# TensorE's program after a branch, written once for each side of it

**Profile.** The page is one execution under the profiler, slowest core; times in us unless marked ns, Lnnn a source line. Parts: engine busy times, 40 slices in busy tenths (PEclk is TensorE's granted clock), DMA queues, the critical chain, the costliest instruction groups (busy, mean ns, idle before and its releaser), DMA issues.

```text
span 227.9 us, 2676 instructions; the slowest of 8 cores (224.3 to 227.9 us)
## 1 busy us (share of the span) xinstructions
PE 207.2 (91%) x1004; PEld 123.3 (54%) x1004; DVE 144.5 (63%) x218; ACT 107.9 (47%) x106; POOL 63.0 (28%) x41
## 2 busy tenths in 40 slices
PE   0289999999999999999998997999999999797992
PEld 0258877544444444444443443588888797474441
DVE  0067865918867547677629777953785452499762
ACT  2457665395494963973943385300400320195610
POOL 0299992040545505505502100000001001007000
PEclk9999999999999999999999999999999999999999
DMA  4899999129999992182191000000002003068995
GB/s 72 286 302 347 348 316 320 55 35 350 275 319 308 339 312 95 26 276 112 29 342 46 23 3 0 0 0 3 0 0 91 2 3 109 4 216 208 193 283 211
DMA packets 11538, 35.68 MB, mean 157 GB/s; under 512 B 1792, under 2 KB 2304, under 8 KB 11520
## 3 DMA queue, kind: packets, MB, share of 16 engines
q1 hardware_dynamic: 9504, 30.54, 40.7%
q0 software_dynamic: 1440, 4.79, 9.5%
q10 hardware_dynamic: 576, 0.11, 0.5%
HBM read 33.07 MB, written 2.36 MB: 155 GB/s over the span
## 4 chain that ended last, share of the span: by engine, by line
PE 68%; DVE 12%; DMA 7%; ACT 4%; issue 3%; SPq 3%; DVEq 0%; ACTq 0%
PE h_ps L527 31%; DMA w_land<-in_W 7%; PE h_ps L529 7%; PE h_ps L659 7%; PE h_ps L791 4%; PE side L506 4%; DVE tok_max L1047 3%; DVE weight_q L1314 2%; PE h_ps L727 2%; PE side L511 2%; DVE h_own L1300 2%; SPq L352 1%; ACT x_hi L827 1%; PE h_ps L546 1%; DVE q L1302 1%
## 5 line engine op out<-in xcount | busy, mean ns | idle before, releaser
L527 PE MATMUL h_ps<-w,x 128*128 128x512 f16 x384 | 86.7, 379 | 0.3 <-DVE tok_max L1047 0.3
L527 PEld LDWEIGHTS h_ps<-w,x 128*128 128x128 f16 x384 | 37.0, 98 | 45.6 <-issue 1.1
L1047 DVE TENSOR_REDUCE tok_max<-h_ps 128x1 f32<-128x1024 f32 x29 | 34.9, 1220 | 22.4 <-PE h_ps L546 19.3
L529 PE MATMUL h_ps<-w_hi,x_hi 128*128 128x512 f32 x112 | 29.2, 407 | 10.6 <-ACT w_hi L858 10.0
L835 ACT ACTIVATE sq<-x 128x2048 bf16<-128x2048 f16 x12 | 22.9, 1906 | 24.8 <-DVE sq_sum L1053 24.8
L529 PEld LDWEIGHTS h_ps<-w_hi,x_hi 128*128 128x128 f32 x112 | 21.5, 195 | 16.3 <-issue 11.9
L412 POOL TENSOR_SCALAR w<-w_land 128x1024 f16<-128x1024 f32 x8 | 23.0, 2898 | 9.2 <-DMA w_land<-in_W 9.2
L827 ACT ACTIVATE x<-x_land 128x1024 f16<-128x1024 f32 x24 | 24.0, 1046 | 2.5 <-DMA x_land<-in_x_t 2.4
L434 POOL DMA_INDIRECT b_packed<-b_rows,packed_rows x10 | 10.3, 1025 | 47.3 <-PE h_ps L546 41.1
L1052 DVE TENSOR_TENSOR sq<-sq 128x1024 bf16<-128x1024 bf16 x16 | 17.3, 1078 | 5.3 <-ACT sq L835 5.3
L444 POOL TENSOR_TENSOR w_sq_sum<-w_sq_sum,w_sq 128x1152 bf16<-128x1152 bf16 x7 | 16.9, 2407 | 2.9 <-ACT w_sq L841 2.8
(11 more groups left out here) (195 smaller groups left out, 271.1 us busy)
## 6 DMA issues: line engine op xcount, KB each, us to landing
x_land<-in_x_t SPq DMA_DIRECT2D x31, 512.0 KB, 7.4
weight_f<-in_weight SPq DMA_DIRECT2D x8, 512.0 KB, 14.2
w_land<-in_W SPq DMA_DIRECT2D x7, 512.0 KB, 14.2
res<-in_bias SPq DMA_DIRECT2D x4, 512.0 KB, 8.1
res<-in_x_rows POOLq DMA_DIRECT2D x4, 512.0 KB, 9.3
out<-res SPq DMA_DIRECT2D x7, 256.0 KB, 4.5
x_land<-in_x_t SPq DMA_DIRECT2D x2, 256.0 KB, 7.4
w_land<-in_W SPq DMA_DIRECT2D x2, 256.0 KB, 8.2
```

Source lines behind the costliest of these rows:

```text
L527: nc.tensor.matmul(ps[:, hs], x_16[:, c % 2, k, tok(j)], w_16[:, k, hs], start=k == 0, stop=False)
L529: nc.tensor.matmul(ps[:, hs], x_hi[:, k, tok(j)], w_hi[:, k, hs], start=k == 0, stop=False)
L1047: nc.vector.tensor_reduce(tok_max[:, n:n + 1], h, AX.X, ALU.max, apply_absolute_value=True).then_inc(screened, 1)
```

**Old kernel.**

| what | value |
|---|---|
| time, median of 3 runs | 230.12 us (230.07 to 258.41) |
| time of the profiled execution | 230.05 us |
| span of the slowest core (core 2) | 227.9 us, cores 224.3 to 227.9 |
| TensorE (PE) busy | 207.2 us, 91% |
| VectorE (DVE) busy | 144.5 us, 63% |
| ScalarE (ACT) busy | 107.9 us, 47% |
| GpSimd (POOL) busy | 63.0 us, 28% |
| instruction queues' bytes (q8, q14) | 0.18 MB and 0.06 MB |
| granted TensorE clock, core 2 | 1.000 |

**Task.**

```python
# x [32,128,1024] f32, W, weight [1024,1024], A [8,16,1024], Bm [8,1024,16], scalings [8], adapter index per sequence
H     = einsum('btd,od->bto', x, W)
delta = einsum('btr,bor->bto', einsum('btd,brd->btr', x, A[idx]), Bm[idx]) * scalings[idx]
h     = H + delta
# FP8 quantise and dequantise, round to float8_e4m3fn, range 448 * 0.8
amax_h, amax_w = max|h|, max|weight|                      # amax_h is over ALL tokens
x_scale = amax_h / (448 * 0.8);  w_scale = max(amax_h, amax_w) / (448 * 0.8)
out = x + einsum('bsd,od->bso', qdq(h, x_scale), qdq(weight, w_scale)) + bias
```

**Modification.**

`with pe.If(many == 1): general path` followed by the rest of the program becomes `with pe.If(many == 0): rest()`, and then `with pe.If(many == 1): general path; rest()`. The rest stands twice in TensorE's program. For `many == 0` the rest follows the branch directly, and the general path with its own copy lies behind it. The matmuls that run, their order and their waits are the same, and the other engines' programs are not touched.

```diff
             many = pe.value_load(flag[0:1, 0:1], min_val=0, max_val=1)
+            def rest():
+                corr(PATH_AT, VALUE_AT)
+                pe.wait_ge(cand_value_ready, 1)
+                turn_column(cand_value[:, 0:1], side[0:1, HALF + P:HALF + 2 * P], cand_value_turned)
+                corr(VALUE_AT, SPREAD_AT)
+                pe.wait_ge(amax_ready, 1)
+                nc.tensor.matmul(side[:, HALF + 2 * P:HALF + 2 * P + 2], ones[0:1, :], amax_row[0:1, :],
+                                 start=True, stop=True).then_inc(amax_spread, 1)
+                corr(SPREAD_AT, FIRST_Q_AT)
...
+                turn_q(0)
+                corr(FIRST_Q_AT, LAST_AT)
+                pe.wait_ge(wide_ready, 1)
+                is_wide = pe.value_load(wide[0:1, 0:1], min_val=0, max_val=1)
+                with pe.If(is_wide == 0):
+                    products2(weight_q8, cast_ready)
+                with pe.If(is_wide == 1):
+                    products2(weight_q, wide_ready_at)
+
+            with pe.If(many == 0):
+                rest()
             with pe.If(many == 1):
 
                 pe.wait_ge(cand_h_ready, len(CAND_PARTS))
...
                 turn_column(all_col[:, 0:1], side[0:1, HALF:HALF + P], every_col_turned)
                 pe.wait_ge(every_col_ready, 2)
-
-            corr(PATH_AT, VALUE_AT)
-            pe.wait_ge(cand_value_ready, 1)
-            turn_column(cand_value[:, 0:1], side[0:1, HALF + P:HALF + 2 * P], cand_value_turned)
...
-            with pe.If(is_wide == 0):
-                products2(weight_q8, cast_ready)
-            with pe.If(is_wide == 1):
-                products2(weight_q, wide_ready_at)
+                rest()
```

More of the change, by code:

```diff
@@ L746, in _, with turn_q, products2, cast_ready @@
             many = pe.value_load(flag[0:1, 0:1], min_val=0, max_val=1)
+            def rest():
[7 more added lines that the diff above has]
+                corr(SPREAD_AT, FIRST_Q_AT)
+                def turn_q(j):
+                    pe.wait_ge(quantised, j + 1)
+                    if j:
+                        pe.wait_ge(q_t_ready, j)
+                    for k in range(KT):
+                        last = nc.tensor.matmul(side[:, cols(k)], q[:, j, cols(k)], ident_bf[:, :],
+                                                start=True, stop=True)
+                    last.then_inc(q_turned, 1)
+                def products2(weights, ready):
+                    for j in range(PER_CHUNK):
+                        pe.wait_ge(q_t_ready, j + 1)
+                        if j == 0:
+                            pe.wait_ge(cand_h_ready, len(CAND_PARTS))
+                        elif j == 1:
+                            pe.wait_ge(corrected, 1)
+                        elif j < HBUFS:
+                            pe.wait_ge(magic_ready, PER_CHUNK)
+                        else:
+                            pe.wait_ge(out_ready, 2 * (j - HBUFS + 1))
+                        for n, part, ps in out_parts(j):
+                            for k in range(KT):
+                                if j == 0 and n == 0:
+                                    ready(k)
+                                last = nc.tensor.matmul(ps, q_t[:, j, k, :], weights[:, k, part],
+                                                        start=k == 0, stop=k == KT - 1)
+                            last.then_inc(out_done, 1)
+                            if (j, n) in TURN_Q:
+                                turn_q(TURN_Q[j, n])
+                def cast_ready(k):
+                    if k < CAST_BY_ACT:
+                        pe.wait_ge(cast_by_act, k + 1)
+                    else:
+                        pe.wait_ge(cast_by_dve, k - CAST_BY_ACT + 1)
+                def wide_ready_at(k):
+                    pe.wait_ge(wide_quantised, k + 1)
+                turn_q(0)
[6 more added lines that the diff above has]
+                    products2(weight_q, wide_ready_at)
```

**Estimate beforehand.** The prediction took the hand-over between TensorE and VectorE at the branch, not throughput, to set the end. Removing the 1.26 us gap, less 0.15 us for caution over the register load, gave 230.1 - 1.1 = 229.0 us, range 228.4 to 230.3 us.

**After the run.** The kernel now needs 0.98% more time.

The time went from 230.24 us to 232.3 us (medians of 8 runs each). The ratio is 1.0098, with a 95% interval of 1.0068 to 1.0128: slower by about 2.3 us (the ratio times 230.2 us), clear of the noise. Executions in which one die ran at a lower granted clock are left out of every ratio here. The profiled execution took 233.1 us; its slowest core is again core 2, with a span of 230.9 us.

What follows compares the result with a forecast made beforehand.

Steps and rivals of the forecast that it cites:

- The gap of 1.26 us: At the branch on core 2: TensorE's stand under "issue", taken as jumping over the general path and fetching code beyond it.
- A gain of 1.1 us likeliest, 0.6 to 1.3 possible: At the TensorE-VectorE hand-over: gain from removing the gap, with 0.15 us taken off; expected to reach the end nearly whole.
- The term that the prediction held open: At the hand-over: VectorE also jumps over its own general path; if it needs until 196.91 us, only 0.6 us is gained.
- The lower bound of 0.6 us: At the hand-over: the gain if VectorE really is ready only at 196.91 us, with the spread at about 197.7 us.
- The last store still has to land then, so it is probably hidden: At the end of TensorE's program: an extra far jump of up to 1.3 us, probably hidden; otherwise about 230.3 us.
- Matmuls are the same: Around the branch: the change removes only the jump and leaves the matmuls as they were; no cost given.

**Why the prediction was wrong.**

Forecast was a gain of 1.1 us, to 229.0 us with a range of 228.4 to 230.3 us; measured were 232.3 us, a loss of about 2.3 us.

**The main cause: TensorE's program became longer, and that slowed the loads of the opening, 185 us before the branch.** The second copy of the code took the program from 3859 to 4108 instructions (a matmul and its weight load counted as one). In the stretch from 6 to 10 us the 8 cores together moved 1863 GB/s in place of 2619, and the first fp16 product started at 43.7 us in place of 41.5 us in the mean of the cores, at 46.2 in place of 42.6 us on the slowest one. The runs show that it is the length. The old branch with three more unrolled rows that never run (4117 instructions) had the late opening and took 1.0144 times the time of before. The old branch with the copy put where it never runs (4109 instructions) took 1.0188 times. The new fall-through with three rows fewer (3850 instructions) had the early opening and took 0.9955 times. The late loads acted through TensorE, which stood longer (1.35 to 2.92 us idle in the opening, mean of the cores) and ran 16.5 in place of 8.5 of its 132 opening matmuls at the slow pace of a start or restart (over 0.5 us each).

**The gap of 1.26 us ahead of the code behind the general path was read as the price of the jump over it, and that was right.** It is gone on every core, and it stays where the jump stays (on core 2 1.30 us with the copy behind the program, 1.58 us with three more rows). The Trainium skill, page "Runtime: NRT & Kernel Launch", section "Instruction fetch mechanics", states that a taken branch whose target is outside the current window forces a DMA fetch of the target page before execution can go on. The trace agrees in that there is a fetch at the jump and none without it: before the change the queue of 16 KB instruction packets that is taken here for TensorE's moved one packet on core 2 between 192 and 194 us, just ahead of the gap, and after the change none from 192 to 200 us. It doesn't show the fetch filling the gap, as the packet took 1.44 us from 192.5 us and had landed when the gap opened at 194.09 us; TensorE went on 1.4 us later.

**"A gain of 1.1 us likeliest, 0.6 to 1.3 possible" at the hand-over was right in its range and a little high in its centre.** The time from the candidate's value to the first of the scales fell by 0.89 us (3.33 to 2.44 us), and by 0.99 us on core 2, from whose rows the 1.1 us were worked out. The term that the prediction held open is the one that cut it: VectorE has its own general path to jump over and became the last to be ready, 1.35 us after it had made the candidate's value on every core. The lower bound of 0.6 us took VectorE as not ready before 196.91 us, but there it was waiting for TensorE; 1.35 us after the candidate's value, which was there at 195.07 us, it would have been ready at 196.42 us.

**"The last store still has to land then, so it is probably hidden" is a step that failed.** This was said of the extra far jump at the end of TensorE's program. The time from the last result to the end of the span was 3.27 us before and 4.22 us after. It was 3.9 to 4.4 us in the profiles of all four kernels that end with a jump over a further block, and 2.5 to 3.6 us in the six that don't. The margin is narrow in one pair: with a wider index input it was 3.6 us without the extra jump and 3.9 us with it. On core 2 the queue taken for TensorE's instructions moved four packets in place of two from 215 us on, and one issue of a store took 2.75 us, from 225.8 us, while a packet took 2.7 us from 225.2 us. The longest issue of each core was 0.5 to 2.5 us before and 1.8 to 2.9 us after. So the jump isn't in the way by TensorE's standing still; its fetches and the last stores share the time. That the fetches hold the stores up is read from the traces and was not isolated in a run. This 0.95 us eats the gain at the branch in the mean of the profiled cores.

**The step that failed the total is a term that the sum put at nothing: "Matmuls are the same" was taken to mean that nothing ahead of the branch can change.** The order of the work was indeed the same, and the fp16 stretch took 103.2 us both times. What changed was the built program, and the sum had no term for it. In the mean of the cores: +2.21 us up to the first fp16 product, -0.89 us hand-over, +0.95 us end, -0.13 us rest, +2.14 us in the span.

**What stays open** is by which way the length acts. In none of the profiles does the stretch from 0 to 30 us show a packet of an instruction queue, so the loads don't share their time with fetches there. Making an input 16 KB wider moved neither the fast opening (1.002) nor the slow one (1.0127), and 256 more instructions for ScalarE did nothing (1.0023). One more unrolled row that never runs (3945 instructions) did nothing either (0.9978), and six more (4375) gave 1.0105, from two executions. So the effect sets in between 3945 and 4108 instructions and doesn't grow in proportion; whether it comes from where the program lies in memory or from how it is made ready ahead of the start wasn't tried. All times count from each core's own first instruction, so whether the cores start nearer to each other with the longer program can't be read from them; from 4 to 6 us the five long programs moved more than the five short ones (1614 to 1917 against 1161 to 1391 GB/s), and only from 6 us on less.

**What to carry to other kernels.**

Copying code to spare a jump has three prices that have to be in the sum: the length of the program, the same jump in the engines that take part in the hand-over, and the jump that is moved to the end. A stand early in a program also brings a slow stretch of TensorE behind it. When only the order or the amount of code changes, compare the first stretch of the two traces before the place of the change. A control with dead code of the same length, and one with the change at the old length, tell layout from mechanism in two runs.

**What the runs showed of the hardware.**

- The length of one engine's program, in code that never runs, moved the total rate of the loads in the opening (6 to 10 us) from 2571 to 2665 GB/s in the five kernels of up to 3945 TensorE instructions to 1713 to 2079 GB/s in the five from 4108 on. No kernel lay between.
- The jump over the general path cost TensorE 0.68 to 1.46 us of standing on the eight cores before the change; the same load and jump on VectorE left 1.35 us between two of its operations, on each of the eight cores, once nothing else hid it.
- After a stand of 2.79 us in the opening TensorE ran eleven matmuls in 4.83 us, where eleven like them took 2.50 us in the kernel before; in the mean of the cores the longer stands made 1.6 us of the 3.0 us by which the stretch up to the first fp16 product grew, and the slow pace about as much (an estimate from eight more slow matmuls, 0.43 in place of 0.23 us each).
- In two kernels that keep the jump three cores stood 1.59, 1.80 and 1.83 us at it, and the granted clock then went from 1.00 to 0.50 (1.2 of 2.4 GHz); the hand-over took 5.1 to 5.7 us there and 3.2 to 3.9 us on the other cores of these kernels. Stands of 1.86 and 1.88 us in a third kernel left the clock at 1.00.
- A far jump after an engine's last operation was not free: the end of the kernel took 3.9 to 4.4 us with it (four kernels) and 2.5 to 3.6 us without it (six).
